# A token mixer and a sorted mixture of experts: y rows loaded group by group, x1 added by TensorE, ScalarE weighing both rows of one round

**Profiler page.** One profiled execution on the slowest core, in us unless ns is written; L12 is line 12 of the kernel. 1 busy time (PEld: TensorE's weight loads), 2 busy tenths in 40 slices (PEclk: granted clock), 3 DMA queues, 4 the chain that ended last, 5 costly groups with the idle time before them and its releaser, 6 DMA issues.

```text
span 250.0 us, 5447 instructions
## 1 busy us (share of the span) xinstructions
PE 203.7 (81%) x1305; PEld 158.8 (64%) x1306; DVE 168.4 (67%) x889; ACT 139.6 (56%) x412; POOL 146.7 (59%) x192
## 2 busy tenths in 40 slices
PE   2989998998889747155985999999995899999910
PEld 2566875576655436045875899898984788656610
DVE  0243652968863774767399887777775268999983
ACT  2234232656670144276781788788874386973753
POOL 8001950057777777777777777777777777750000
PEclk9999999999999995759798899999999599999985
DMA  5892000011111111264432344533449337114224
GB/s 163 255 329 87 3 0 1 1 36 53 50 49 53 53 54 56 61 160 109 139 98 65 103 122 97 130 97 101 119 108 387 116 98 220 55 45 178 77 85 168
DMA packets 22344, 26.13 MB, mean 105 GB/s; under 512 B 4262, under 2 KB 16441, under 8 KB 22316
## 3 DMA queue, kind: packets, MB, share of 16 engines
q1 hardware_dynamic: 17958, 16.84, 23.8%
q0 software_dynamic: 4320, 8.96, 10.7%
q10 hardware_dynamic: 38, 0.01, 0.0%
HBM read 14.15 MB, written 11.64 MB: 103 GB/s over the span
## 4 chain that ended last, share of the span: by engine, by line
PE 54%; DVE 31%; DMA 5%; issue 4%; ACT 3%; SPq 1%; DVEq 1%; ACTq 0%
PE bank L777 12%; PE bank L761 9%; PE bank L507 3%; PE bank L487 3%; PE bank L557 3%; PE bank L580 3%; PE bank L550 3%; PE bank L488 3%; PE bank L744 3%; DVE st L1521 3%; DVE by_token L1512 2%; PE bank L770 2%; DMA gates_then_xb<-buckets 2%; PE bank L501 2%; PE bank L540 2%
## 5 line engine op out<-in xcount | busy, mean ns | idle before, releaser
L1628 POOL DMA_INDIRECT buckets<-pay,dest x64 | 61.9, 966 | 36.1 <-issue 33.4
L1636 POOL DMA_INDIRECT y_rows<-powers_then_yb,row_ids x71 | 68.7, 967 | 21.7 <-issue 15.5
L999 ACT ACTIVATE hidden<-bank,bcol 128x128 f32<-128x128 f32 x144 | 41.0, 371 | 6.6 <-PE bank L761 5.6
L777 PE MATMUL bank<-w_sb,hidden 128*128 x288 | 44.0, 298 | 0.0
L761 PE MATMUL bank<-xbT,x_tok 128*128 128x128 f32 x288 | 40.1, 285 | 1.5 <-ACT xbT L981 0.8
L777 PEld LDWEIGHTS bank<-w_sb,hidden 128*128 128x128 f32 x288 | 37.0, 201 | 4.1 <-issue 0.8
L761 PEld LDWEIGHTS bank<-xbT,x_tok 128*128 128x128 f32 x288 | 36.9, 201 | 1.9 <-ACT xbT L981 1.2
L989 ACT ACTIVATE x_tok<-w_sb 128x256 f32 x72 | 26.3, 431 | 6.3 <-issue 6.3
L1469 DVE SCALAR_TENSOR_TENSOR powers_then_yb<-z1T,powers_then_yb,gbc 128x128 f32<-128x128 f32 x72 | 22.2, 349 | 5.1 <-DVE powers_then_yb L1464 0.8
L981 ACT ACTIVATE xbT<-bank 128x512 f32<-128x512 f32 x18 | 10.8, 598 | 22.3 <-PE bank L744 22.2
L1454 DVE TENSOR_TENSOR z1T<-bank,gates_then_xb 128x256 f32<-128x256 f32 x36 | 15.1, 420 | 11.5 <-PE bank L777 11.5
(11 more groups left out here) (193 smaller groups left out, 392.0 us busy)
## 6 DMA issues: line engine op xcount, KB each, us to landing
gates_then_xb<-buckets SPq DMA_DIRECT2D x72, 64.5 KB
by_token<-y_rows SPq DMA_DIRECT2D x8, 520.0 KB, 4.7
x_tok<-in_L_attn_x_dram SPq DMA_DIRECT2D x8, 256.0 KB, 5.6
out_dram<-out_rows SPq DMA_DIRECT2D x8, 256.0 KB, 2.5
y_rows<-powers_then_yb,row_ids POOLq DMA_INDIRECT x71
w_sb<-in_L_ffn_w_dram SPq DMA_DIRECT2D x1, 1024.0 KB
buckets<-pay,dest POOLq DMA_INDIRECT x64, 2.3
buckets<-pad SPq DMA_DIRECT2D x9, 64.5 KB
```

What stands on the lines that cost most here:

```text
L777: ins = mm(ps_o[h][:, i * P:(i + 1) * P], hidden[q % 2][:, s, c, :], w2_sb[:, bass.ds(e * (FC * P) + c * P, P)], start=False, stop=(i == 1 ...
L999: ins = f(hidden[q % 2][:, s, c, :], ps_hid[(q % 2) * 2 + s // 2][:, at:at + P], ACT.Gelu, bias=bcol[:, bass.ds(e[s] * FC + BIAS_ROW + c, 1)])
L1628: pool.indirect_dma_start(buckets, bass.IndirectOffsetOnAxis(ap=dest[:, k, t:t + 1], axis=0), pay[k][:, t, :], None).then_inc(scattered[g ...
L1636: pool.indirect_dma_start(y_rows, bass.IndirectOffsetOnAxis(ap=row_ids[q][:, s:s + 1], axis=0), yb[q][:, s, :], None).then_inc(yb_stored[q ...
```

**Old kernel.**

| | before |
|---|---|
| time, median of 3 (lowest to highest) | 252.1 us (251.26 to 252.94) |
| the profiled execution, its time and its span | 251.7 us, 250.0 us |
| granted TensorE clock, mean share of full speed | 0.928 |
| PE busy (share of the span) | 203.7 us (81%) |
| VectorE busy | 168.4 us (67%) |
| ScalarE busy | 139.6 us (56%) |
| GpSimd busy | 146.7 us (59%) |
| DMA, mean rate | 105 GB/s |

**Reference program.**

```python
scores = xt @ gate_w
ew, ei = jax.lax.top_k(scores, 2)
ew = softmax(ew)                                  # two weights per token
wE[e, t] = sum_k ew[t, k] * (ei[t, k] == e)
h = gelu(xt @ w1[e] + b1[e])                      # 128 -> 256
o = h @ w2[e] + b2[e]                             # 256 -> 128
y = layernorm(xt + o, eps=1e-6) * ln_g[e] + ln_b[e]
out = sum_e wE[e, t] * y[e, t]
x = layernorm(xt + out, eps=1e-5)                 # xt is x1, the output of the mixer stage
```

**Modification.** Three things are changed. SyncE issues the loads of groups 0 to 3 one by one, each behind the bucket loads of one of the batches 14 to 17, and not all four behind batch 14; VectorE starts the scales of the first half beside batch 16 and not 15, and those of the third round beside the weighing of the second round, not beside the last batch. TensorE adds x1 (`pay[0]`) by a product with the identity for all groups, and VectorE's weighing is a plain `tensor_scalar`. ScalarE weighs rows 1 of the third round, behind the normalising of the first round, and VectorE those of the second and fourth; the lists of steps of VectorE follow that.

```diff
--- before.py
+++ after.py
@@ -125,11 +125,12 @@
     OT = 2 * TPG
     NB = 4
     FIRST_HALF_LOAD = HALF_BATCHES + NB
-    FIRST_HALF_ROOTS = FIRST_HALF_LOAD + 1
+    FIRST_HALF_ROOTS = FIRST_HALF_LOAD + 2
     PARTS = 3
     BATCHES = TILES // BT
     LOOPED = BATCHES // NB
     assert DIM == P and HALF == 2 and GW == 512 and CH * SEQS == P and E == 8 and FC == 2
+    assert BATCHES - FIRST_HALF_LOAD == QUADS
     assert CAP >= TOKENS + P and EARLY_BATCHES < HALF_BATCHES
     assert TILES % BT == 0 and TILES >= TOP * TOKENS // P + E - 1
     assert NB <= EARLY_BATCHES < 2 * NB
@@ -445,8 +446,8 @@
                 load_batch(b, b % NB, b // NB)
                 if b == FIRST_HALF_LOAD:
                     rows_stored(HALF_BATCHES)
-                    for g in range(QUADS):
-                        load_rows(g)
+                if b >= FIRST_HALF_LOAD:
+                    load_rows(b - FIRST_HALF_LOAD)
             rows_stored(THIRD_ROUND_BATCHES)
             for g in range(QUADS, GROUPS - 2):
                 load_rows(g)
@@ -821,11 +822,9 @@
 
             def payload_and_bias(g):
                 h, q = g // QUADS, g % QUADS
-                if g < OT // TPG:
-                    mm(final[g][:].rearrange("p (j d) -> p j d", d=P), ident, pay[0][:, tiles_of(g), 0:P],
-                       start=True, stop=False)
+                mm(final[g][:].rearrange("p (j d) -> p j d", d=P), ident, pay[0][:, tiles_of(g), 0:P], start=True, stop=False)
                 mm(final[g][:], wET[:, h, :], lnb_sb[:, tiles_of(q), :].rearrange("k j d -> k (j d)"),
-                   start=(g >= OT // TPG), stop=False)
+                   start=False, stop=False)
 
             def weighed_rows(g):
                 pe.wait_ge(t0_ready, g + 1)
@@ -833,10 +832,8 @@
                    start=False, stop=False)
                 for j in range(TPG):
                     t = g * TPG + j
-                    if t < OT:
-                        pe.wait_ge(t1_by_scalar, t + 1)
-                    else:
-                        pe.wait_ge(t1_ready, t + 1 - OT)
+                    r = t // OT
+                    pe.wait_ge(t1_ready if r % 2 else t1_by_scalar, t + 1 - (r + 1) // 2 * OT)
                     ins = mm(final[g][:, block_of(j)], ident, yin[:, t * TOP + 1, 0:P], start=False, stop=(j == TPG - 1))
                 ins.then_inc(sums_ready, 1)
 
@@ -1057,8 +1054,8 @@
                     if j % TPG == TPG - 1:
                         ins.then_inc(t0_ready, 1)
 
-            def weigh_second():
-                for t in range(OT):
+            def weigh_second(r):
+                for t in range(r * OT, (r + 1) * OT):
                     row = yin[:, t * TOP + 1, 0:P]
                     f(row, row, ACT.Copy, scale=scale[:, t, 1:2]).then_inc(t1_by_scalar, 1)
 
@@ -1072,10 +1069,11 @@
                         ins.then_inc(out_ready, 1)
 
             weigh_first(0)
-            weigh_second()
+            weigh_second(0)
             weigh_first(1)
             weigh_first(2)
             normalise_out(0)
+            weigh_second(2)
             weigh_first(3)
             normalise_out(1)
             normalise_out(2)
@@ -1492,8 +1490,7 @@
             first_half_scales = scales(0, 0, HALF)
             third_round_scales = scales(1, 2, 1)
             for b in range(BATCHES):
-                expert_rows(b, b % NB, b // NB, third_round_scales if b == BATCHES - 1 else
-                            first_half_scales if b >= FIRST_HALF_ROOTS else iter(()))
+                expert_rows(b, b % NB, b // NB, first_half_scales if b >= FIRST_HALF_ROOTS else iter(()))
                 if b == 0:
                     later_table()
                 if b == 1:
@@ -1509,7 +1506,7 @@
                 for j in range(OT):
                     t = r * OT + j
                     row = yin[:, t * TOP + 1, 0:P]
-                    stt(row, row, scale[:, t, 1:2], pay[0][:, t, 0:P], ALU.mult, ALU.add).then_inc(t1_ready, 1)
+                    ts(row, row, scale[:, t, 1:2], None, ALU.mult).then_inc(t1_ready, 1)
                     yield
 
             def second_statistics(r):
@@ -1543,11 +1540,9 @@
                     next(other, None)
                 alone(other)
 
-            alone(third_round_scales)
-            alone(weigh_second(1))
+            together(weigh_second(1), third_round_scales)
             alone(second_statistics(0))
-            together(second_norm_scales(0), weigh_second(2))
-            alone(second_statistics(1))
+            together(second_norm_scales(0), second_statistics(1))
             together(scales(2, 3, 1), second_norm_scales(1))
             alone(weigh_second(3))
             alone(second_statistics(2))
```

**Effect.** New time over old: 1.0098, so slower.

| | before | changed |
|---|---|---|
| time, median of 4 (lowest to highest) | 251.68 us (250.79 to 252.94) | 254.66 us (253.66 to 255.38) |
| the profiled execution, its time and span | 251.7 us, 250.0 us | 253.66 us, 251.9 us |
| ratio to before, 95% interval | | 1.0098 (1.0057 to 1.0139) |

A forecast was written before the change was run, and what follows sets the result against it. GpSimd's stores and the last loads were to bound the span near 249.3 us (250.0 before); x1 on TensorE and ScalarE's late weighing were to move the end about 1 us later than before. Forecast 253.0 us, range 250.3 to 256.5.

The forecast's parts named there:

- The stall of 6.2 us goes: Around batch 13, TensorE's wait for bucket rows and slow stretch vanish, 6.2 us; VectorE finishes expert batches near 213, not 219.4.
- Little of that reaches the end: Last stage: GpSimd's last store starts at 221.96 regardless, last loads leave at 224.35, fourth round can't start much before 229.5.
- The bound of 249.3 us of span: Fourth round from about 229.5 plus 19.8 us of following span: bound near 249.3, against 250.0 before.
- x1 on TensorE costs 5 to 6 us: Last stage: x1 for six more groups on TensorE, just under 1.02 us each, mostly hidden by starting 6 us earlier.
- The sums of round three at 232.4 and of round four at 239.4: TensorE's last-stage sums, with ScalarE's round-three weighing after normalising round one; round four was 238.6 before; end about 1 us later.
- VectorE's plain scaling saves a few tenths: VectorE's weighing in the last stage, now without adding x1, saves a few tenths of a us at most.
- TensorE's clock may fall again in the gaps of the tail: Risk in the tail: TensorE's clock falls in new gaps, as after the stall, some 3 us more; no separate chance given.
- "within 1%": Outcome class for the whole kernel's time against before: chance 0.54; faster by over 1% had 0.13.
- "slower": Outcome class for the whole kernel: slower than before by over 1%, chance 0.33.
- The other side that was named: Round four: TensorE isn't what ends last and the last loads land at 228, giving 250.5 us; no separate chance given.

**Why the prediction was right, and which of its terms were short.**

The main cause of the 1.0%: in the changed kernel TensorE's list in the last stage sets the end. It is entered 6.1 us earlier (209.76 and not 215.85) and is 8.3 us longer: 5.2 us of products that add x1 for six more groups, 1.95 us in the third round, where TensorE waits for ScalarE's weighing of rows 1, and 1.2 us in the first. The products and the wait in the third round are over the mark only together: with the third round's rows 1 back on VectorE the kernel ran at 0.9999 of the time before, with x1 of two of the rounds back on VectorE at 0.9943, and with both as in the changed kernel at 1.0098. Undoing either brings TensorE's last four products back to where they were (237.83 and 237.55; 237.56 before). There VectorE, held by the last loads, is nearly as late: it waited only 0.35 and 0.24 us more for TensorE's last sums.

- *The stall of 6.2 us goes, and TensorE and VectorE are 6 us ahead.* Right in the main, and in its size partly by luck: TensorE's wait for bucket rows fell from 3.84 to 0.92 us, and VectorE began its last stage at 213.56 (213 was said). Of TensorE's 6.1 us, 5.2 came from the stall (1.3 us of it were left), and 0.9 were there before the loads in this execution.
- *Little of that reaches the end, because GpSimd's stores end at the same time and the last loads depend on them.* Right, and it is the step that carries the forecast. GpSimd's last store started at 222.17 (221.96 before), and VectorE's wait for the loads ended at 229.32. With the new loads alone (x1 and the weighing as before) the ratio was 0.9983, with VectorE waiting 5.71 us for the last loads; in a kernel that also left out the wait for the last stores, and read other rows in their place, it was 0.9778. So some 4 to 5 us lay behind the stores (5.2 by the ratios, 3.8 by the medians). The bound of 249.3 us of span that was worked out for this agrees with six of the ten executions of the kernel with the loads alone, which have 248.8 to 249.4 us. It is a little high: four of the ten with x1 of two rounds on VectorE have 248.6 to 249.1 us.
- *x1 on TensorE costs 5 to 6 us.* Right, at the lower end: three times 1.71 or 1.72 us, 5.2 in all. A group costs 0.86 us from start to start, and not just under the 1.02 us that a line shows as its duration.
- *The sums of round three at 232.4 and of round four at 239.4, so an end 1 us later.* This is the term that was mis-sized. By the end of their lines, as the 238.6 of the kernel before is read, the sums came at 233.91 and at 240.84, 1.5 and 1.4 us later than said. What follows them was said to become longer and became 0.3 us shorter, so the span grew by 1.9 us and not by 1. The chain behind the term was right (ScalarE's weighing waits for its normalising, that for the norm, that for the statistics, and those for TensorE's sums of round two). Most of the miss lies ahead of it: the sums of round two came at 225.02 and not near 224, as the 1.23 us of the first round, where TensorE waits for ScalarE's first weighing, were not counted. Some 0.5 us lie in the chain itself, where ScalarE hands over a row each 0.29 us, so that the four products behind it took 1.35 us and not 1.05. The Trainium skill, page "ScalarE: Activation LUTs", section "What ACT_TABLE_LOAD costs", gives an ACTIVATE 186 ns and 0.833 ns per element, 93 ns for a pointer operand, and 93 ns of overlap; from that the estimate is 293 ns for 128 elements with a pointer as scale. The trace agrees: eight of them stretch from 230.31 to 232.66, 294 ns each.
- *VectorE's plain scaling saves a few tenths.* Right, eight rows took 1.65 us where they took 2.19. The Trainium skill, page "VectorE: DVE Perf Modes", section "Mode 2×_2P — use both read ports for one tensor", has float32 `tensor_scalar` between SBUF tiles at two elements a cycle; the trace agrees with the direction, 67 ns saved per row of 128 elements. It bought nothing, as VectorE then waited for TensorE.
- *TensorE's clock may fall again in the gaps of the tail.* It did not in the changed kernel: between 220 and 240 us the granted clock was 1.00, with a gap of 1.49 us. It did in the profiled execution of the loads alone, after 5.05 us without work.
- The time forecast was 253.0 us, the measured one 254.66 us, inside the range of 250.3 to 256.5 us. It lies at the bound between "within 1%" and "slower", of which the first was thought likelier. The other side that was named (TensorE isn't what ends last, 250.5 us) did not happen.

Left open: the ratio gives 2.5 us more, and the profiled executions 1.9; no other execution of the changed kernel was traced. Also open is what the later start of the first half's scales costs by itself. ScalarE's first weighing began 2.42 us after TensorE entered the stage, and before 2.06 us ahead of it; the 1.23 us of the first round are argued from these rows, and weren't tested alone: every kernel with the new loads also had the later scales.

**What to carry to other kernels.**

Before a stall is priced, follow the engine that never stalls: here GpSimd, behind by several tiles and with no idle time but its own gaps, fixed the time of the last loads, and taking a stall of 5 us off TensorE was worth nothing that could be measured (0.9983, 0.9946 to 1.0019). The time that such a removal frees is slack to be spent on the engine that gained it, up to its size and no more; with TensorE 6.1 us ahead, a list that was 6.4 us longer still fitted (0.9999, third round's rows 1 on VectorE), and one that was 8.3 us longer did not (1.0098). An engine's list runs in order, so work that is handed to an idle engine behind a step that waits for someone else's late result starts as late as that result.

**What the runs showed of the hardware that was not expected.**

The wait behind the four row loads isn't a fixed size: it was 3.84 us, followed by TensorE at the lower clock, in the profile of the kernel before, and 1.77 us in that of the changed kernel with the four loads at once, whose four times spread from 256.65 to 260.31 us. With the loads one by one it was between none and 1.25 us over six profiles (1.25 us with the third round's rows 1 on VectorE, none with the loads alone).

TensorE's list is reproduced to the hundredth of a microsecond when it is what binds: 30.03, 30.04 and 30.03 us from entry to the last four products, in three kernels that enter the stage at 209.76, 212.75 and 210.47 us. The span is then the start of those products and 12.1 us, in each of them. The entry itself is not so steady. TensorE reaches the same place of the expert stage, ahead of the first row load, at 180.32 to 183.27 us in the eight profiles (181.59 before, 180.70 in the changed kernel, 182.84 with the four loads at once). So where TensorE's list binds, up to 3 us of difference between two profiles can be older than the change that is compared.
